# Early item chunks visited two at a time between the key matmuls

## The edit

The early chunks are taken in pairs, in six visits after steps 2, 7, 12, 18, 23 and 29 (the last holds one chunk). VectorE copies both chunks of a visit in the step after. In SyncE's queue the second chunk's buffer is reloaded one place (one step) after the first one's. The order of the matmuls within a chunk, the buffers and the banks are the same.

```diff
-    step_of = [2 + (n * (STEPS - 5)) // (EARLY - 1) for n in range(EARLY)]
-    early_after = {t: n for n, t in enumerate(step_of)}
-    assert len(early_after) == EARLY and max(early_after) < STEPS
+
+    visits = [range(n, min(n + 2, EARLY)) for n in range(0, EARLY, 2)]
+    step_of = [2 + ((n // 2) * (STEPS - 5)) // (len(visits) - 1) for n in range(EARLY)]
+    early_after = {step_of[visit.start]: visit for visit in visits}
+    assert len(early_after) == len(visits) and max(early_after) < STEPS
...
-            queue += [(1.5 * n if n < RING else step_of[n - RING] + 1.3, load_items, n) for n in range(EARLY + RING)]
+            queue += [(1.5 * n if n < RING else step_of[n - RING] + 1.3 + (n - RING) % 2, load_items, n) for n in range(EARLY + RING)]
...
                 if t - 1 in early_after:
-                    take_early(early_after[t - 1])
+                    for n in early_after[t - 1]:
+                        take_early(n)
                 weigh(t, 1)
...
                 keys(t, 3)
                 if t in early_after:
-                    if early_after[t] == 0:
+                    if early_after[t].start == 0:
 
                         pe.wait_ge(q_copied, 1)
-                    products(early_after[t])
+                    for n in early_after[t]:
+                        products(n)
```

More of the change, by code:

```diff
@@ L603, in _ @@
             if STEPS - 1 in early_after:
-                take_early(early_after[STEPS - 1])
+                for n in early_after[STEPS - 1]:
+                    take_early(n)
             maximum(STEPS - 1)
```

## The computation

```python
B, S, H = (256, 200, 512)
ITEMS, HIST = (12500, 50)
q = last_memory @ We.T
k = jnp.einsum('bsh,ih->bsi', all_memory, Ue)
score = jnp.einsum('bsh,h->bs', jnp.tanh(q[:, None, :] + k), Ve[0])
attn = jax.nn.softmax(score, axis=1)
ctx = jnp.einsum('bs,bsh->bh', attn, all_memory)
cat = jnp.concatenate([ctx, last_memory], axis=1)
logits = cat @ item_matrix_transpose          # [256, 1024] x [1024, 12500]
logits = logits.at[rows, mask].set(-1000000000.0)
return jax.nn.softmax(logits, axis=1)
```

## Baseline

| what | value |
|---|---|
| time, median of 3 | 411.12 us (410.68 to 411.78) |
| the profiled execution | 411.85 us, span 410.0 us on its slowest core |
| TensorE busy, whole span | 380.8 us (93%) |
| TensorE busy, 30 to 300 us | 270 of 270 us |
| VectorE / ScalarE busy | 280.3 us (68%) / 239.2 us (58%) |
| granted TensorE clock up to 345 us / after | 1.00 / 0.89 of full speed |
| DMA share and rate, 30 to 75 us | 0.93, 278 GB/s |
| the same, 120 to 200 us / 345 to 410 us | 0.45, 141 GB/s / 0.87, 280 GB/s |

### One profiled run, no edit

How to read it: one execution, slowest core, us unless ns; L and a number is a source line. 1 busy time by engine, 2 the same in 40 slices (tenths; PEclk the granted TensorE clock), 3 DMA queues, 4 the chain that set the end, 5 groups by cost and what they waited for, 6 DMA issues and landing times.

```text
span 410.0 us, 6255 instructions; the slowest of 8 cores (408.6 to 410.0 us)
## 1 busy us (share of the span) xinstructions
PE 380.8 (93%) x2020; PEld 318.1 (78%) x2020; DVE 280.3 (68%) x842; ACT 239.2 (58%) x581; POOL 88.1 (21%) x104
## 2 busy tenths in 40 slices
PE   0999999999999999999999999999999999999930
PEld 0999797997997979979979799799799894333210
DVE  1379777787787786886886858859969988222250
ACT  3377575675775766866856668668657764122230
POOL 3073011011122113232211313212414331000000
PEclk9999999999999999999999999999999999999985
DMA  7999799999733632337346372374484569999938
GB/s 168 322 330 266 229 289 320 325 286 328 256 132 125 202 126 56 107 129 216 105 142 200 117 247 87 123 237 126 136 254 120 188 183 288 310 338 344 329 103 250
DMA packets 19457, 86.48 MB, mean 211 GB/s; under 512 B 5568, under 2 KB 7776, under 8 KB 13024
## 3 DMA queue, kind: packets, MB, share of 16 engines
q1 hardware_dynamic: 16368, 81.75, 62.7%
q0 software_dynamic: 2384, 3.23, 3.5%
q10 hardware_dynamic: 672, 1.10, 1.1%
HBM read 81.26 MB, written 4.81 MB: 210 GB/s over the span
## 4 chain that ended last, share of the span: by engine, by line
PE 85%; DMA 10%; DVE 2%; ACT 1%; issue 0%; DVEq 0%; SPq 0%
PE k_ps L660 69%; PE logit_ps L689 13%; DMA items<-items_l 8%; DMA ue_raw<-ue_l 2%; PE score_ps L672 2%; PE logit_ps L699 1%; DVE logits L639 1%; DVE x L536 1%; ACT logits L475 0%; ACT x_hi L385 0%; DVE logits L616 0%; ACT ue_hi L437 0%; DVE neg_max L528 0%; ACT attn L410 0%; PE score_ps L732 0%
## 5 line engine op out<-in xcount | busy, mean ns | idle before, releaser
L660 PE MATMUL k_ps<-x_hi,ue_hi 128*128 128x400 f32 x512 | 177.8, 347 | 10.6 <-ACT x_hi L385 10.6
L660 PE MATMUL k_ps<-x_lo,ue_hi 128*128 128x400 f32 x512 | 177.2, 346 | 0.0
L660 PE MATMUL k_ps<-x_hi,ue_lo 128*128 128x400 f32 x512 | 177.1, 346 | 0.0
L422 ACT ACTIVATE th<-k_ps,q_t 128x200 f32<-128x200 f32 x256 | 92.3, 421 | 63.5 <-PE k_ps L660 63.4
L660 PEld LDWEIGHTS k_ps<-x_hi,ue_hi 128*128 128x128 f32 x512 | 96.5, 189 | 18.8 <-ACT ue_hi L437 10.6
L519 DVE SCALAR_TENSOR_TENSOR weighted<-th,ve,weighted 128x400 f32<-128x400 f32 x96 | 62.1, 647 | 56.4 <-ACT weighted L431 41.2
L660 PEld LDWEIGHTS k_ps<-x_hi,ue_lo 128*128 128x128 f32 x512 | 97.1, 190 | 0.0
L660 PEld LDWEIGHTS k_ps<-x_lo,ue_hi 128*128 128x128 f32 x512 | 96.5, 188 | 0.0
L345 POOL DMA_INDIRECT mask_bias<-masked_const,where x50 | 51.2, 1024 | 184.5 <-DMA mask_bias<-masked_const,where 178.4
L689 PE MATMUL logit_ps<-items,cat 128*64 128x512 f32 (+1 forms) x416 | 87.4, 570 | 2.3 <-DMA items<-items_l 1.9
L536 DVE CUSTOM_DVE_ANT_0 x<-x,attn 128x200 f32<-128x200 f32 x256 | 83.2, 380 | 0.7 <-ACT attn L410 0.6
(11 more groups left out here) (62 smaller groups left out, 148.5 us busy)
## 6 DMA issues: line engine op xcount, KB each, us to landing
items<-items_l SPq DMA_DIRECT2D x48, 1024.0 KB, 12.9
x<-x_l SPq DMA_DIRECT2D x31, 800.0 KB, 5.6
mask_bias<-logits POOLq DMA_DIRECT2D x1, 1562.5 KB, 16.7
mask_now<-mask_bias POOLq DMA_DIRECT2D x12, 128.0 KB, 3.2
probs_out<-logits SPq DMA_DIRECT2D x2, 768.0 KB, 9.1
we_raw<-we_l SPq DMA_DIRECT2D x1, 1024.0 KB, 11.6
items<-items_end SPq DMA_DIRECT2D x4, 212.0 KB, 17.2
probs_out<-logits ACTq DMA_DIRECT2D x1, 821.0 KB, 7.7
```

Source lines behind the costliest of these rows:

```text
L422: made = nc.scalar.activation(th[:, m, cols], k_ps[:, m, cols], ACT.Tanh, bias=q_t[:, m, row:row + 1])
L660: made = nc.tensor.matmul(k_ps[:, m, 0:COLS], weights[:, k, w], moving[:, k], start=(k == 0 and n == 0), stop=(k == KT - 1 and n == 2))
```

## Expected

TensorE was taken to bound the changed part: five switches fewer at 0.28 us save about 1.4 us, the late x of step 7 may give back a few tenths, giving 409.9 us, range 409.0 to 411.8.

## On the chip

The edit cost 0.97% of the run time.

The changed kernel took 416.0 us as the median of four executions, against 410.9 us for the kernel before on the same chip. The ratio is 1.0097, with an interval of 1.0049 to 1.0145: about 1% slower, where 409.9 us was predicted. One execution at 443.6 us, in which the cores of one die ran at a lower clock, is left out of the ratio; the median of the other three is 414.5 us. The profiled execution, at 412.97 us, was the fastest of the four; its span is 411.1 us on the slowest core and 405.2 us on the fastest, where the kernel before had 408.6 to 410.0 us.

The account below looks back on a forecast made before the run.

Parts of the forecast that it names:

- The collision: In SyncE's queue, chunk 7 before x of step 7, 4 MB of items ahead: may give back a few tenths.
- The slack: At x of step 7: 1.8 us between ScalarE wanting it and a score matmul on TensorE being held.
- The landing: x of step 7, issued at about 70.4 us, would land at about 81 us at 278 GB/s.
- The demand: ScalarE wants x of step 7 near 79.5 us.
- The strongest way to a slower kernel: Loads of steps 3 to 12 fall behind, x of steps 7 to 9 about 1 us late each; end 412.8 us.
- The price of a switch: TensorE from keys to products and back: 0.10 + 0.11 + 0.07 = 0.28 us; five cost about 1.4 us.
- the price of nothing for five steps without a visit: On TensorE from 30 to 300 us: busy all the time, no row puts a wait down to VectorE.
- The path to the end: At the tail, the last nine chunks' loads start earlier by what the keys save, so the gain should reach the end.

## Looking back

### Why the prediction was wrong

**The main cause is the place of one load.** In the changed kernel the reload of chunk 7 stands ahead of the x of step 7, so that x has 4 MB of items in front of it and lands 3.9 to 7.4 us after ScalarE is ready for it. With that reload alone moved behind x, and all six visits as they were, the ratio fell from 1.0097 to 0.9995. With the same reload moved ahead in the kernel before, which has no pair, it rose to 1.0210 (there the queue also stood still for 9.6 us, so the stall was longer). The rival, that a visit of 7 us or two copies in a row on VectorE do the harm, fell with the first of these, as every pair was still there; taking the first pair apart as well left the ratio at 0.9999. What holds of it is that a long gap between visits costs something, but elsewhere (below).

**The collision was seen and mis-sized, and this is the step that failed.** The prediction named this load and these 4 MB and expected a landing at 81 us, a demand of ScalarE at 79.5 us and 1.8 us of slack before TensorE is held, so a loss of a few tenths. The slack was right: on each core TensorE was held 1.9 us less than ScalarE waited (4.21 against 6.14 us on core 1). Three other terms were off:

- The landing: ScalarE began on this x, which it had waited for, at 81.1 to 85.9 us over the eight cores, on four of them after 83 us. The backlog was counted too small. From an issue at 70.4 us to 81 us, 278 GB/s move 2.9 MB, but on core 1 the last of the four item loads ahead landed at 82.3 us, and the first only at 72.4 us. So nearly 5 MB, this x with them, had still to move at the issue, and that took 14.4 us although the rate, 333 GB/s, was above the 278 that were assumed.
- The demand: ScalarE was ready at 77.2 to 78.6 us, 78.4 us on core 1, not at 79.5 us. With the slack, x had to be there by about 80.3 us on core 1.
- The clock: the prediction had no term for what follows a stall. After 4.2 us without a matmul the granted clock was 0.52, and the key matmuls started 0.33 us apart in place of 0.18 us for 14 matmuls, about 2.1 us more. Over the eight cores the hold and the slow matmuls behind it cost 3.7 to 7.5 us, 5.4 us on average (two score matmuls of neighbouring steps stand 8.92 us apart where nothing is held; what the steps up to 7 took above that), against a gain of at most 1.8 us.

The Trainium skill, in *TensorE: Matmul & The Clock Gate*, section *Wait — 56ns, not 53.3ns?*, says that back-to-back matmuls start N / 1.2 GHz apart while the array is cold; for 400 columns that gives an estimate of 333 ns, and this trace agrees with 0.33 us.

**The strongest way to a slower kernel was near the right one and too small.** It had the loads fall behind at 278 GB/s, put x of steps 7 to 9 late by about 1 us each and the end at 412.8 us. Of these three only the x of step 7 was late, by 3.9 us at least, behind one load too many and not for a low rate. The forecast range ended at 411.8 us.

**The price of a switch was roughly right, and its way to the end was not free.** The prediction had 0.28 us a switch, 1.4 us for five. Over the same eight chunks, four visits took 1.42 us less than eight on every core, so a switch costs 0.35 us and five would give 1.8 us. The second step that failed is the price of nothing for five steps without a visit: no row put a wait of TensorE down to VectorE, and the prediction took that to hold with fewer visits. From step 24 or so on GpSimd adds the masks to the early chunks, and nearly each addition makes an operation of VectorE some 1 us longer (1.37 us in place of 0.36 us). A visit gives VectorE 3.5 us in which TensorE needs nothing from it. The kernel before had one after step 26; the changed one has none between steps 23 and 29. With the late load cured, TensorE lost 2.0 us on the mean core there, to holds and slow matmuls, against 0.3 us in the kernel before. That took the whole gain: 411.9 us against 411.8 us. With the fifth pair taken apart as well, so one visit after step 23 and one after step 26, the loss was 0.1 us and the kernel took 410.8 us against 412.3 us. With the pair kept and the additions cut to 16 columns, there was no hold and it took 409.8 us.

The Trainium skill, in *SBUF — State Buffer*, section *SBUF: two separate sides*, says that an operation of VectorE with two inputs in SBUF and one of GpSimd that reads SBUF exclude each other for the whole instruction. The trace agrees: the multiplication of x with the attention has two such inputs, and took 1.37 us in place of 0.36 us when it started 0.02 us after an addition of 1.16 us.

**The path to the end was judged rightly.** The prediction held that loads of the last nine chunks start earlier by what the keys save. With seven visits (the fifth pair apart) and x of step 7 ahead of chunk 7, the product after the last key started 1.1 us earlier on average than before, and the kernel became 0.36% faster, 1.5 us.

**What stays open.** In the profiled execution of the changed kernel the keys ended 3.2 us later on the mean core than before, yet the mean of the eight spans is 409.2 us in both. From the product after the last key to the end of the span it took 65.4 us on average, against 68.7 us before. It is 66.5 us in the kernel before with chunk 7's reload moved ahead, whose cores had also drifted apart in the stall, and 67.7 us in the changed kernel with x of step 7 on time. That cores which are no longer in step disturb each other's item loads and stores less would fit, but no run tests it. The other executions of the changed kernel, which had slowest cores at 412.7 and 415.7 us, were not traced.

### What to carry to other kernels

Where loads of two kinds share one queue, look at each load that keeps its deadline when a larger one moves ahead of it: its landing is the backlog in bytes over the rate of that stretch, and its deadline reaches through every engine that takes it in order. Price a stall of TensorE of some microseconds at its length plus the half-speed matmuls behind it, here 2 us on 4. Short breaks of the bottleneck engine, such as a visit to another product, can be the time in which its suppliers catch up: before merging them, look for the stretch where the suppliers' margin is smallest (here 1.8 us in most steps and under 1 us in several steps from 25 on) and keep the breaks there.

### What the runs showed of the hardware

- Switching TensorE from 400-column key matmuls on 128 columns of weights to item products on 64 and back costs 0.35 us, the same on all eight cores to 0.01 us.
- A stretch of 30 steps of keys and eleven chunks had the same length, 304.78 us, on all eight cores when nothing was held, to 0.01 us, while five executions of that kernel took 409.2 to 410.6 us. With such a stretch tenths of a microsecond can be read from a single profile.
- Behind a hold of TensorE of 2.0 us (core 6 of the changed kernel with x of step 7 on time) the key matmuls started 0.33 us apart too, which cost 1.6 us. Behind one of 4.2 us (core 1 of the changed kernel) it was 2.1 us.
- In the stall of the changed kernel, of each pair of neighbouring cores, the odd one got its x later: first use at 82.3, 81.1, 81.9 and 81.8 us on cores 0, 2, 4 and 6, and at 84.5, 85.9, 84.4 and 83.7 us on cores 1, 3, 5 and 7. The Trainium skill, in *HBM Reference*, section *Specifications (TRN2)*, says that the two cores of a pair share the bandwidth of their memory; whether that is why the odd one came second, no run here shows.
